# Where TensorE transposes the next unit's gathered rows in an expert stage

**Trace summary.** How to read it: one execution, slowest core, us unless ns; L and a number is a source line. 1 busy time by engine, 2 the same in 40 slices (tenths; PEclk the granted TensorE clock), 3 DMA queues, 4 the chain that set the end, 5 groups by cost and what they waited for, 6 DMA issues and landing times.

```text
span 585.5 us, 13118 instructions
## 1 busy us (share of the span) xinstructions
PE 513.1 (88%) x3760; PEld 454.7 (78%) x3761; DVE 374.6 (64%) x1227; ACT 280.0 (48%) x705; POOL 375.2 (64%) x708
## 2 busy tenths in 40 slices
PE   5999999999999999943999899999898998899640
PEld 3878788888888887742998899898898988889530
DVE  2336877676767675765667775867768577766530
ACT  4444574747474747334544643624535344533210
POOL 2556666666666666521477767767677776767765
PEclk9899999999999999955799899999999999999865
DMA  6264333423333335100336452543535334333333
GB/s 181 62 199 113 99 104 99 110 91 109 92 105 94 104 92 176 37 22 22 104 53 159 87 126 56 114 104 55 145 62 149 64 55 101 64 51 59 55 54 51
DMA packets 44504, 53.81 MB, mean 92 GB/s; under 512 B 10982, under 2 KB 34275, under 8 KB 44483
## 3 DMA queue, kind: packets, MB, share of 16 engines
q1 hardware_dynamic: 33154, 37.32, 21.7%
q0 software_dynamic: 11328, 16.24, 16.9%
HBM read 38.11 MB, written 15.43 MB: 91 GB/s over the span
## 4 chain that ended last, share of the span: by engine, by line
issue 14%; POOL 13%; PE 12%; DVE 10%; DMA 5%; POOLq 3%; ACT 2%; DVEq 1%; ACTq 0%
PE bank L956 12%; POOL hw L460 4%; POOL hg L451 4%; DMA out<-yo,sidx_now 3%; POOL out L471 3%; DVE act L906 3%; DVE prod L902 1%; DMA hg<-payload,gidx_now 1%; POOLq L457 1%; DVE wu_sb L748 1%; POOL sidx_now L469 1%; POOL sidx_u L453 1%; ACT act L600 1%; ACT off L520 1%; POOL gidx_now L449 1%
## 5 line engine op out<-in xcount | busy, mean ns | idle before, releaser
L471 POOL DMA_INDIRECT out<-yo,sidx_now x58 | 95.2, 1642 | 22.7 <-POOL sidx_now L469 13.9
L956 PE MATMUL bank<-wd_sb,act 128*128 128x256 f32 x642 | 92.8, 292 | 15.2 <-DVE act L906 15.0
L956 PE MATMUL bank<-hgT,wg_sb 128*128 128x256 f32 x642 | 97.6, 289 | 7.5 <-issue 5.5
L604 ACT ACTIVATE gel<-bank 128x256 f32<-128x256 f32 x107 | 40.9, 382 | 125.3 <-PE bank L956 125.2
L956 PEld LDWEIGHTS bank<-wd_sb,act 128*128 128x128 f32 x642 | 81.0, 192 | 23.8 <-DVE act L906 16.6
L956 PE MATMUL bank<-hgT,wu_sb 128*128 128x256 f32 x642 | 95.7, 286 | 0.0
L956 PEld LDWEIGHTS bank<-hgT,wg_sb 128*128 128x128 f32 x642 | 86.6, 195 | 9.4 <-issue 7.5
L956 PEld LDWEIGHTS bank<-hgT,wu_sb 128*128 128x128 f32 x642 | 86.1, 194 | 0.0
L451 POOL DMA_INDIRECT hg<-payload,gidx_now x62 | 62.4, 1006 | 27.1 <-POOL gidx_now L449 17.1
L906 DVE TENSOR_TENSOR act<-prod,act 128x256 fp32r<-128x256 f32 x107 | 67.8, 644 | 3.3 <-ACT act L600 1.7
L902 DVE TENSOR_TENSOR prod<-gel,bank 128x256 f32<-128x256 f32 x107 | 44.0, 419 | 37.0 <-ACT gel L604 32.5
(11 more groups left out here) (177 smaller groups left out, 998.3 us busy)
## 6 DMA issues: line engine op xcount, KB each, us to landing
ctx_sb<-ctx_rows SPq DMA_DIRECT2D x32, 336.0 KB
raw_g<-wg SPq DMA_DIRECT2D x8, 512.0 KB, 4.3
raw_u<-wu SPq DMA_DIRECT2D x8, 512.0 KB, 5.1
raw_d<-wd SPq DMA_DIRECT2D x8, 512.0 KB, 3.7
x_sb<-x SPq DMA_DIRECT2D x32, 112.0 KB, 2.5
payload<-h_sb SPq DMA_DIRECT2D x32, 112.0 KB, 1.9
out<-base SPq DMA_DIRECT2D x32, 112.0 KB, 1.9
ctx_sb<-ctx_rows SPq DMA_DIRECT2D x32, 39.0 KB
```

The costliest lines, as they stand in the source:

```text
L471: gp.indirect_dma_start(out=out, out_offset=bass.IndirectOffsetOnAxis(ap=sidx_now[:, i:i + 1], axis=0), in_=yo[:, i, :], in_offset=None, c ...
L604: sc.activation(gel[:, f, :], bank[1 + f][:, 0:UNIT], ACT.Gelu).then_inc(gel_ok[f], 1)
L956: return t.matmul(o, l, r, start=first, stop=last)
```

**Starting point.**

| | before |
|---|---|
| time, median of 3 | 583.44 us (582.89 to 588.92) |
| span of the profiled execution | 585.5 us |
| TensorE busy in the span | 513.1 us (88%) |
| VectorE, GpSimd, ScalarE busy | 374.6, 375.2, 280.0 us |
| scatters `out<-yo` (two per unit) | 58 |
| gelu instructions of the expert stage (four per full unit, one per fallback unit) | 107 |
| transposes of gathered rows (four per unit) | 120 |
| TensorE busy and granted clock, 290 to 400 us | 103.52 us of 110.00, 0.98 |
| TensorE busy and granted clock, 400 to 500 us | 91.70 us of 100.00, 1.00 |

**Reference program.**

```python
probs = softmax(x @ Wr)
w_topk, e_topk = top_k(probs, 2)                 # 2 of 8 experts per token
buf = zeros((8, 1024, 256)).at[e_flat, pos].set(x_rep, mode='drop')
h = rms(buf, norm_w[:, None, :])
gate = gelu(einsum('ech,ehf->ecf', h, Wg))       # H = 256, F = 512
up = einsum('ech,ehf->ecf', h, Wu)
buf_out = einsum('ecf,efh->ech', gate * up, Wd) + buf
combined = x + sum over the 2 experts of w * buf_out[token's row]
fout = gelu(fh @ fWg) * (fh @ fWu) @ fWd + x     # for tokens that an expert had no room for, F = 128
out = where(overflow, fout, combined)
```

**Modification.** The call of `next_hT` in TensorE's unit moves into the loop over the chunks, behind the second one (behind the only one in a fallback unit). The four transposes, what they wait for and what they signal are the same. ScalarE's, VectorE's and GpSimd's programs are not touched.

```diff
@@ -1102,7 +1102,8 @@
                                           hgT[:, b, h * UNIT:(h + 1) * UNIT],
                                           h == 0 and (a, b) == (0, 0), h == 1 and (a, b) == (1, 0))
                     last.then_inc(gu_ps[f], 1)
-                next_hT(pe.snap(g * 16 + 32))
+                    if f == min(1, ft - 1):
+                        next_hT(pe.snap(g * 16 + 32))
 
                 pe.wait_ge(s["yo_ok"], pe.snap(g * 2 + 2))
                 pe.wait_ge(s["wd_split"], e1)
```

**After the run.** Run time went up by 3.2%.

| | before | after |
|---|---|---|
| time, median | 586.18 us (582.89 to 589.62, 4 runs) | 605.35 us (605.12 to 605.86, 4 runs) |
| span of the profiled execution | 585.5 us | 603.4 us |
| mean distance of `hw` products, 18 inner rounds | 9.39 us | 10.36 us |
| mean distance of `hw` products, 7 rounds that open an expert | 12.18 us | 12.06 us |
| TensorE busy, 290 to 400 us | 103.52 us | 97.14 us |

The ratio is 1.0319, 95% interval 1.0248 to 1.0389: slower. The kernel before scatters by about 1.4% from run to run (beside the experiments it had medians of 588.43 us in 25 runs and 587.31 us in 19), the changed one by 0.1% in its four.

What follows compares the result with a forecast made beforehand. In inner units, GpSimd's round and TensorE's round with VectorE's last act were both taken to bound the kernel at about 9.4 us. 583.4 + 18 (inner units) + 3 (opening units) gives about 604 us, range 593 to 614.

Steps and rivals of the forecast that it cites:

- Where the gather lands: TensorE before chunk three: second gather lands at about 405.1, so about 0.5 us wait and chunk three about 0.8 us late.
- The ring: Inner units, hw over gather, landing, transposes, chunk three to next hw: 3.79, 2.9, 0.23, 3.65, so 10.6 us against 9.4.
- clash: VectorE's last act sharing its time with GpSimd's hw: last two act took 2.14 us instead of about 0.9.
- What that costs: Inner units, those following another of their own expert: 1.0 us each for about 18, so 18 us.
- The units that open an expert: In 8 units the gather has landed, so only the 0.46 us of transposes counts, about 3 us in all.
- The way to the other side: Last chunk's act comes after hw, no longer sharing its time: about 576 us; chance of faster by over 1% 0.04.

**Why the prediction was right.**

Main cause of the outcome: with TensorE's wait for the gathered rows ahead of the third of the four gate and up chunks, each inner unit (one that follows a unit of its own expert) closes a ring. GpSimd's product `hw`, the gather behind it (one buffer, so it may not start sooner), its landing, chunk three, gelu, prod, `wi_next`, and `hw` again. A round, from one `hw` to the next, takes 10.36 us on average, where it took 9.39 us before; 18 such rounds are 17.5 us of the 17.9 us by which the two profiled spans differ. Three runs show it. With TensorE's wait alone behind the second chunk, and the transposes left at the end, the kernel took 603.01 us, 1.0262 of the kernel before; with the whole change it took 605.35 us, 1.0319 of it. With the changed order but `wi_next` made one chunk earlier, so that the third chunk is no part of the ring, it took 585.91 us, 0.9985 of the kernel before; the earlier `wi_next` alone, without the change, gave 583.7 us, 0.9955, so by medians at most 0.4% can be left of the change's cost. With the transposes one chunk later it took 587.9 us, 0.9992.

Point by point:

- **Where the gather lands.** The forecast was a wait of 0.5 us behind chunk two and a chunk three that begins 0.8 us late. In the round that starts with the `hw` of 407.81 us it is 0.30 us of wait and 0.73 us of delay. The 0.5 us left out that TensorE does the first half of the transposes, 0.24 us, before it waits for the second gather; with that, the rows of the kernel before give a wait of 0.34 us. Over the 18 inner rounds the wait is 0.68 us on average, from 0.24 to 1.11 us.
- **The ring.** The forecast was 10.6 us, or 10.1 us where `hw` runs without a clash. Measured in one round: 3.29 us from `hw` to its second gather (407.81 to 411.10), 2.86 to its landing (413.96), 0.21 to chunk three (414.17), 3.47 to the end of `wi_next` (417.64), 0.41 to `hw` (418.05), in sum 10.24 us. The last step was put at some 0.2 us, and there the 10.1 us falls short. The lower value was the nearer one, but not because the clash is gone: VectorE's last act starts 0.02 us behind `hw`, as before. `hw` takes 1.03 us because GpSimd was idle before it; in the kernel before, too, it took 1.04 us at 408.42, where 0.21 us of idle time stood ahead of it. The mean over all inner rounds is 10.36 us, as four are 10.47 to 11.02 us long, two of them with a gather that took 3.64 and 3.52 us to land.
- **What that costs.** 1.0 us for each of 18 inner units, 18 us, was forecast; 0.97 us and 17.5 us were measured.
- **The units that open an expert.** 0.46 us for each of the eight was forecast and booked as about 3 us in all (it is 3.7 us). Seven of them cost nothing (12.18 us a round before, 12.06 us after), the first of the stage 0.5 us. This term was mis-sized. At one such place, shown below, VectorE is behind with splitting the next expert's weights, and TensorE's 0.46 us disappears in its backlog: chunk three, late as it is, ended at 383.78 us, before VectorE came to its first product. In three other kernels with the transposes or the wait moved (the wait alone, the transposes without a wait, the transposes one chunk later) these rounds are 12.05 to 12.13 us as well. VectorE's timeline of the changed kernel at that place, where the gelu of the second chunk started at 381.96:

```profile
381.63 0.75 DVE L748 SCALAR_TENSOR_TENSOR wg_sb<-raw_g,raw_n,wg_sb 128x512 fp32r<-128x512 f32 x1
382.29 0.74 DVE L748 SCALAR_TENSOR_TENSOR wu_sb<-raw_u,raw_n,wu_sb 128x512 fp32r<-128x512 f32 x1
382.95 0.75 DVE L748 SCALAR_TENSOR_TENSOR wg_sb<-raw_g,raw_n,wg_sb 128x512 fp32r<-128x512 f32 x1
383.62 0.74 DVE L748 SCALAR_TENSOR_TENSOR wu_sb<-raw_u,raw_n,wu_sb 128x512 fp32r<-128x512 f32 x1
384.28 0.41 DVE L902 TENSOR_TENSOR prod<-gel,bank 128x256 f32<-128x256 f32 x1
```

- **The missing 3 us in the total.** 604 us was forecast from 583.44 us; 605.35 us came beside 586.18 us. The forecast rise of 21 us is about 2 us more than the measured 19.2 us and 3 us more than the 17.9 us of the spans, and the median that it started from was about 3 us lower than the one measured beside the change. The two nearly cancel, so it is luck that the total hit closer than its terms.
- **The way to the other side.** It was that the last act and `hw` no longer meet, for a time of about 576 us. They do meet: the act pair beside the `hw` of 407.81 us took 1.64 us. That is 0.5 us shorter than the 2.14 us beside the `hw` of 398.43 us in the kernel before, but the kernel before has such a pair too (1.63 us at 408.45), and by the chain of waits the act is no link between the `hw` of 407.81 us and that of 418.05 us, so no gain of it can be seen in the rounds.
- **Order and wait together.** With the transposes moved but reading a constant tile, without any wait, inner rounds were 9.73 us: 0.35 us over the kernel before, 0.26 us over the same edit in the old order. The wait alone gave 10.26 us, 0.87 us over. Together they give 0.97 us, not the sum of 1.1 to 1.2 us. In the ring the transposes count for 0.1 us only: from the landing of the second gather to the first matmul of chunk three it is 0.24 us with them and 0.13 us without. The first half is done before that gather lands.

The Trainium skill ("DMA: Bandwidth & Descriptors", section "Anatomy of one DMA — SWDGE (gpsimd) path") gives about 2.0 us fixed plus the bytes over 436 GB/s for a transfer issued from GpSimd. By this fit of the Trainium skill the 139 KB of one gather (128 rows of 272 fp32 words) would be estimated at 2.3 us. The trace has 2.8 to 3.0 us from issue to landing between 380 and 410 us of the kernel before, 2.7 to 4.1 us over the whole stage, and the measurement decides. The Trainium skill says there also that most of the fixed part is the receipt of the last write; no run here shows that.

**What to carry to other kernels.**

The cost of a moved wait is not read from the wait. TensorE waited 0.24 us for the gather in some rounds and 1.00 us in others, and the rounds were 10.17 and 10.32 us long, 0.8 and 0.9 us longer than before, because what the wait delayed was what released the next gather. Before an operation is moved ahead of others, ask whether the operations behind it feed the request that it waits for, and add up the loop; if the loop is longer than the present round, that is the new round. To cut it, move either end: here the consumer one chunk later gave 587.9 us, and the release of the next gather one chunk earlier 585.91 us, against 605.35 us with the change and 586 to 588 us without it.

**What the runs showed of the hardware.**

VectorE's act that starts beside GpSimd's `hw` is held up for as long as `hw` lasts. In the changed kernel one act ran from 407.83 us for 1.30 us, against a median of 0.42 us, and ended 0.29 us behind `hw` (407.81 and 1.03 us); in the kernel before one ran from 398.46 us for 1.81 us, 0.30 us past its `hw` (398.43 and 1.54 us). The Trainium skill ("SBUF — State Buffer", section "SBUF: two separate sides") says that the port pair shared by the two engines is held for a whole instruction by the one that started first. Both traces agree with that.

The act pair takes 0.5 us less where `hw` has idle time ahead of it. Where `hw` directly follows a scatter, its recorded span overlaps the scatter's: in the kernel before the scatter ran from 397.32 us for 1.57 us, to 398.89 us, and `hw` ended 1.08 us behind that. In the changed kernel the `hw` of 397.54 us overlaps its scatter by 0.05 us, took 1.12 us and ended 1.07 us behind it. So 1.54 us of `hw` in the first case are 0.46 us beside the scatter's end and a product of the usual length, and the act is held through both. A scatter alone does not hold an act: in the kernel before an act of 0.42 us ran at 405.61 us inside the scatter of 404.71 us (1.63 us). What holds it during the overlap was not tried.

The changed kernel's four times lie within 0.1% of each other, where those of the kernel before lie within 1.4%. A loop of fixed links would be a natural reason, but the kernel with the wait alone has the same loop, and its four times lie within 0.8% (600.46 to 605.17 us). Why the times vary was not tried.
